# Eight offsets instead of four in each register load, on TensorE and VectorE, in a graph network kernel

### What is the reference?

```python
def _L0_gnn_ref(x, values, row, col):        # message stage and its sums
    msgs = values[:, None] * x[col]
    out = jax.ops.segment_sum(msgs, row, num_segments=N_NODES)
    return out
...
def _gcn_conv(x, src, dst, W, b):            # twice: both convolutions
    ...
    h = x * (deg_out ** (-0.5))[:, None]
    h = h @ W
    m = jax.ops.segment_sum(h[src], dst, num_segments=N)
    return m * (deg_in ** (-0.5))[:, None] + b
...
x = x + _L0_gnn_ref(_layernorm(x, axis=-1), edge_weight, src, dst)
x = x + _L0_ffn_ref(_layernorm(x, axis=-1)[None], ...)[0]
x = x + _L1_gnn_ref(_layernorm(x, axis=-1), ...)
x = x + _L1_ffn_ref(_layernorm(x, axis=-1)[None], ...)[0]
```

### Which lines change?

Every `table_offsets` on TensorE and VectorE in these stages reads eight values instead of four. In the message stage TensorE reads the eight offsets of the next eight items at the end of the round before, instead of four ahead of each half. In the convolutions TensorE still reads the count of needed blocks once for four items, and its eight offsets six items ahead instead of four offsets three items ahead; VectorE reads eight in front of every eighth item.

```diff
--- before.py
+++ after.py
@@ -1269,8 +1269,8 @@
 
             def s_quad(q, end):
 
-                if q % 2 == 0 or q == EARLY:
-                    n = min(4 - 2 * (q % 2), NPR - 2 * q)
+                if q % 4 == 0 or q == EARLY:
+                    n = min(8 - 2 * (q % 4), NPR - 2 * q)
                     offs[2 * q:2 * q + n] = table_offsets(DVE_, ROW_SA[:, 2 * q:2 * q + n], (T - 1) * (D + 1))
                 if q + 1 < end and not by_act(q + 1):
                     s_onehots(q + 1)
@@ -1417,12 +1417,12 @@
 
                 v.memset(GC[:, :, D:D + 1], 1.0).then_inc(z("conv_one"), 1)
                 for i in range(NI):
-                    if i % 4 == 0:
-                        offs = table_offsets(DVE_, ROW_D[:, i:i + 4], (T - 1) * (D + 1))
+                    if i % 8 == 0:
+                        offs = table_offsets(DVE_, ROW_D[:, i:i + 8], (T - 1) * (D + 1))
                     v.wait_ge(z(f"{tag}_mm"), i + 1)
                     if i:
                         v.wait_ge(z("conv_add"), CONV[tag] * NI + i)
-                    acc = ACCf[:, bass.ds(offs[i % 4], D + 1)]
+                    acc = ACCf[:, bass.ds(offs[i % 8], D + 1)]
                     v.tensor_tensor(acc, acc, ps[i % 8][:, 0:D + 1], ALU.add).then_inc(z("conv_add"), 1)
                     if side is not None and i % 8 == 6:
                         next(side, None)
@@ -1743,15 +1743,17 @@
                 pe.matmul(bank[:, 5 * T:9 * T], TRIB[:, 2, :], fours[:, 0:4 * T], start=False, stop=True,
                           skip_group_check=True).then_inc(z("m_rank"), 1)
 
-            def messages(n, h):
-
-                offs = table_offsets(PE_, ROW_D[:, 8 * n + 4 * h:8 * n + 4 * h + 4], (T - 1) * D)
+            def places_of(n):
+                return table_offsets(PE_, ROW_D[:, 8 * n:8 * n + 8], (T - 1) * D)
+
+            def messages(n, h, offs):
+
                 pe.wait_ge(z("m_oht"), 8 * n + 4 * h + 4)
                 for k in range(4):
                     i = 8 * n + 4 * h + k
                     if i >= 3:
                         pe.wait_ge(z("m_row"), i - 2)
-                    pe.matmul(ps[i % 3][:, 0:D], OHT[:, i % 8, :], XNf[:, bass.ds(offs[k], D)], start=True, stop=True
+                    pe.matmul(ps[i % 3][:, 0:D], OHT[:, i % 8, :], XNf[:, bass.ds(offs[4 * h + k], D)], start=True, stop=True
                               ).then_inc(z("m_mm"), 1)
 
             def sorted_sum(q):
@@ -1770,16 +1772,19 @@
             ranks(0)
             pe.wait_ge(*norms("ln0", "norm", NCH))
             pe.wait_ge(z("rows_set"), 1)
+            offs = places_of(0)
             for n in range(NB8):
                 if n + 1 < NB8:
                     ranks(n + 1)
-                messages(n, 0)
+                messages(n, 0, offs)
                 quads = range(quads_by(n - 1), quads_by(n))
                 for q in quads[:1]:
                     sorted_sum(q)
-                messages(n, 1)
+                messages(n, 1, offs)
                 for q in quads[1:]:
                     sorted_sum(q)
+                if n + 1 < NB8:
+                    offs = places_of(n + 1)
                 if n in ROW_AT:
                     r = ROW_AT.index(n)
                     pe.wait_ge(z("pair_diag"), r + 1)
@@ -1880,20 +1885,25 @@
             def item_products(tag):
 
                 pe.wait_ge(z("conv_one"), CONV[tag] + 1)
+                def needed(i):
+                    return pe.value_load(ROW_N[:, i // 4:i // 4 + 1], min_val=1, max_val=NBLK)
+
                 def places(i):
-                    return (pe.value_load(ROW_N[:, i // 4:i // 4 + 1], min_val=1, max_val=NBLK),
-                            table_offsets(PE_, ROW_C[:, i:i + 4], (UC - 1) * (D + 1)))
-                after = places(0)
+                    return table_offsets(PE_, ROW_C[:, i:i + 8], (UC - 1) * (D + 1))
+                need, after = needed(0), places(0)
                 for i in range(NI):
+                    if i % 8 == 0:
+                        offs = after
                     if i % 4 == 0:
-                        need, offs = after
                         pe.wait_ge(z(f"{tag}_landed"), need)
                     if i % 4 == 1 and i + 3 < NI:
-                        after = places(i + 3)
+                        need = needed(i + 3)
+                    if i % 8 == 2 and i + 6 < NI:
+                        after = places(i + 6)
                     pe.wait_ge(z("conv_oh"), CONV[tag] * NI + i + 1)
                     if i >= 8:
                         pe.wait_ge(z("conv_add"), CONV[tag] * NI + i - 7)
-                    pe.matmul(ps[i % 8][:, 0:D + 1], OHP[:, i % OHR, :], GCf[:, bass.ds(offs[i % 4], D + 1)],
+                    pe.matmul(ps[i % 8][:, 0:D + 1], OHP[:, i % OHR, :], GCf[:, bass.ds(offs[i % 8], D + 1)],
                               start=True, stop=True).then_inc(z(f"{tag}_mm"), 1)
```

### What did one profiled run look like?

How to read it: one execution, slowest core, us unless ns; L and a number is a source line. 1 busy time by engine, 2 the same in 40 slices (tenths; PEclk the granted TensorE clock), 3 DMA queues, 4 the chain that set the end, 5 groups by cost and what they waited for, 6 DMA issues and landing times.

```text
span 5765.3 us, 62185 instructions
## 1 busy us (share of the span) xinstructions
PE 3768.6 (65%) x13653; PEld 2779.9 (48%) x13653; DVE 2212.5 (38%) x6146; ACT 1943.3 (34%) x4711; POOL 2837.1 (49%) x2838
## 2 busy tenths in 40 slices
PE   1555556777699799999355555555655555555568
PEld 0333335555488588888233333333433333333457
DVE  8443344565465511111233332333433333333741
ACT  5323332222255322222333333333433333333521
POOL 0666665555500133333366666666266666666013
PEclk9776778998897899999666666666766767766769
DMA  2333335666597344444433333333233333333212
GB/s 77 107 107 104 107 108 172 199 199 200 179 298 230 116 111 110 110 111 110 138 91 91 91 89 92 90 91 91 82 91 91 91 90 92 91 90 90 81 41 32
DMA packets 322626, 660.18 MB, mean 115 GB/s; under 512 B 60683, under 2 KB 142923, under 8 KB 322150
## 3 DMA queue, kind: packets, MB, share of 16 engines
q0 software_dynamic: 148960, 365.25, 21.7%
q1 hardware_dynamic: 173318, 290.95, 16.6%
HBM read 488.94 MB, written 174.87 MB: 115 GB/s over the span
## 4 chain that ended last, share of the span: by engine, by line
PE 21%; issue 15%; DVE 6%; another core or an unknown queue 4%; ACT 2%; DVEq 2%; DMA 1%; SPq 1%; POOLq 0%; ACTq 0%; POOL 0%
PE bank L1896 17%; DVE reg_b L1426 3%; PE bank L1843 2%; PE bank L1854 1%; ACT reg_a L838 1%; PE bank L1815 1%; DVEq L322 1%; ACT reg_a L848 1%; DVE small L909 1%; DVEq L1426 0%; PE bank L1877 0%; DMA conv_rows<-work 0%; DVEq L1424 0%; DVE work L1632 0%
## 5 line engine op out<-in xcount | busy, mean ns | idle before, releaser
L1896 PE MATMUL bank<-work,reg_a 128*128 x3520 | 1346.2, 534 | 1160.8 <-issue 897.7
L688 POOL DMA_INDIRECT work<-conv_rows,tables x1662 | 1572.3, 946 | 969.7 <-issue 479.7
L1896 PEld LDWEIGHTS bank<-work,reg_a 128*128 128x128 f32 x3520 | 849.7, 262 | 1657.2 <-issue 1531.2
L1426 DVE TENSOR_TENSOR reg_b<-reg_b,bank 128x257 f32 x1760 | 743.7, 423 | 1675.4 <-PE bank L1896 557.1
L649 POOL DMA_INDIRECT messages<-work,small x880 | 887.3, 1008 | 554.7 <-ACT work L759 264.4
L1754 PE MATMUL bank<-reg_b,reg_a 128*128 x1760 | 612.2, 486 | 489.0 <-issue 256.9
L848 ACT ACTIVATE reg_a<-reg_a,ones 128x512 f32<-128x512 f32 x440 | 316.0, 718 | 1515.5 <-PE bank L1896 741.3
L759 ACT ACTIVATE work<-bank,tables 128x256 f32<-128x256 f32 x880 | 399.1, 474 | 1061.3 <-PE bank L1754 635.4
L1754 PEld LDWEIGHTS bank<-reg_b,reg_a 128*128 128x128 f32 x1760 | 370.7, 234 | 698.6 <-issue 657.3
L838 ACT ACTIVATE reg_a<-iota,tables 128x128 f32<-128x128 f32 x1760 | 562.6, 391 | 44.3 <-DVEq L1563 13.1
L670 POOL DMA_INDIRECT residual_rows<-work,slot_t x112 | 178.2, 1591 | 477.9 <-DVE work L1384 308.2
(11 more groups left out here) (372 smaller groups left out, 3795.9 us busy)
## 6 DMA issues: line engine op xcount, KB each, us to landing
reg_b<-messages SPq DMA_DIRECT2D x290, 258.0 KB
reg_a<-in_L_ffn_W_dram SPq DMA_DIRECT2D x56, 1024.0 KB, 5.4
work<-messages SPq DMA_DIRECT2D x128, 258.0 KB, 3.5
reg_a<-item_rows SPq DMA_DIRECT2D x110, 256.0 KB
work<-conv_rows,tables POOLq DMA_INDIRECT x1662
b_rows<-messages SPq DMA_DIRECT2D x96, 258.0 KB
messages<-work,small POOLq DMA_INDIRECT x880
conv_rows<-work SPq DMA_DIRECT2D x14, 896.0 KB, 4.0
```

The lines of the kernel that those rows point to most:

```text
L688: g.indirect_dma_start(GC[:, u, 0:D], None, table, bass.IndirectOffsetOnAxis(ap=BSRC[:, b_:b_ + 1], axis=0)).then_inc(z(f"conv_in{u // 4}" ...
L1426: v.tensor_tensor(acc, acc, ps[i % 8][:, 0:D + 1], ALU.add).then_inc(z("conv_add"), 1)
L1896: pe.matmul(ps[i % 8][:, 0:D + 1], OHP[:, i % OHR, :], GCf[:, bass.ds(offs[i % 4], D + 1)], start=True, stop=True).then_inc(z(f"{tag}_mm"), 1)
```

### How long did it take before?

| | us |
|---|---|
| median of 3 runs | 5764.89 (5764.66 to 5777.4) |
| the profiled execution's own time | 5766.95 |
| its span in the profile | 5765.3 |
| TensorE busy | 3768.6 (65%) |
| GpSimd busy | 2837.1 (49%) |
| VectorE busy | 2212.5 (38%) |
| ScalarE busy | 1943.3 (34%) |

### What was predicted before the run?

It took GpSimd's gathers, and how far TensorE and VectorE keep up, to pace the convolutions. About 20 us from VectorE's exposed loads, against a small fixed part saved per load, summed to +14 us: 5779 us, range 5740 to 5825.

### Did it help?

Run time went up by 0.62%.

With eight offsets in a load the kernel takes 5799.03 us (median of 10 runs, 5782.55 to 5823.82) against 5764.77 us (10 runs, 5760.44 to 5777.4): ratio 1.0062, 95% interval 1.0044 to 1.0079, slower. The profiled execution took 5792.51 us, its span is 5790.9 us, 25.6 us more than the span before.

A forecast was written before the change was run, and what follows sets the result against it.

The forecast's parts named there:

- the direction: Whole kernel: chances 0.44 of slower, 0.31 of within 0.3% and 0.25 of faster.
- What a load costs: Register loads: about 232 ns a value and almost no fixed part, so eight take about 1.9 us in one piece.
- The count of loads saved: Loads on TensorE and VectorE: a small fixed part saved in each of some 505, set against the loss.
- What of it shows on VectorE: Convolutions and sums: 1.48 us exposed by eight against 1.10 us for two fours, 108 us of VectorE's queue.
- the share of loads on the chain of waits: VectorE's loads: 58 us of 313 us exposed lie on the chain, under a fifth, so 108 us becomes about 20 us.
- TensorE's longer loads: TensorE's bursts: longer pieces may open gaps, but gathers hide most of them; no size given.
- The other side: Loads have fixed latency, values nearly free; half the exposed chain loads and some of TensorE's go: about 5735 us; faster 0.25.

### Why the direction was right and the place and size of the loss were not

**The main cause.** VectorE's loads of eight in the late sums, the 126 quads left when the message stage is over, slow the kernel. With these loads alone, 31 of eight values, the kernel took 1.0056 (1.0043 to 1.007) of the time before, the whole change 1.0062 (1.0044 to 1.0079); with eight in the message stage's products alone it took 0.9996, in both convolutions alone 0.9997, in the sums beside the message stage alone 0.998. In the late sums TensorE needs about 1.74 us for each quad (eight matmuls) and is the bound: it was busy 188.8 of 190 us in the kernel before. VectorE makes the one-hot matrices of every second quad (ScalarE those of the others) while TensorE works on the quad between. A load of 1.83 us ahead of them, together with the two additions in between, outlasts that quad; with a load of 0.95 us this seldom happens. The weight loads' wait for the one-hots rose from 4.5 us (10 times) to 22.3 us (26 times), and the stage from 239.2 to 258.1 us. With these loads alone the wait was 23.1 us and the stage 256.9 us; with the same loads one quad earlier in the program the wait was 14.8 us, the stage 247.2 us, and the kernel 16.5 us faster.

**What a load costs: right.** The prediction took about 232 ns for a value and almost nothing for a load, and 1.9 us for eight. Measured: 293 ns for one, 506 ns for two, 947 ns for four and 1827 ns for eight on VectorE (the single one on TensorE), 1927 ns for eight on TensorE. Fewer loads won next to nothing since the values were the cost. The count of loads saved was low: some 505 were put in the sum, and 614 went (330 on TensorE, 284 on VectorE). The Trainium skill, "Runtime: NRT & Kernel Launch", section on instruction fetch mechanics, puts a register load at about 200 ns a register even in bulk, there for registers read from HBM; these loads read SBUF, and their slope, 220 ns from four to eight on VectorE, is near it.

**What of it shows on VectorE: right as a stall, but not as a cost.** The prediction had 1.48 us exposed by a load of eight against twice 0.55 us for four. The trace of the whole change shows it in the convolutions: where the additions (L1426) follow one another, the one behind a load has a gap of 1.64 us in front, the others 0.20 us, so 1.44 us are exposed.

```profile
3505.36 0.42 DVE L1426 TENSOR_TENSOR reg_b<-reg_b,bank 128x257 f32 x1 [1.64 <-PE bank L1906]
3505.98 0.42 DVE L1426 TENSOR_TENSOR reg_b<-reg_b,bank 128x257 f32 x1 [0.20 <-DVE reg_b L1426]
```

From there the prediction went over to a sum: 0.38 us for each eight, times 285, times the share of loads on the chain of waits, under a fifth. That step failed, for two reasons. The share was read from a chain that begins at 2777 us and so holds no load of the message stage's sums. And one share for all loads does not price them: what a stall costs hangs on how much work the engine that waits for it still has. In the convolutions 220 loads of eight on VectorE, for which the prediction had 84 us of queue time and most of its 20 us, moved the time by -0.03% (-0.15 to +0.09%). In the late sums 31 loads, 12 us of extra exposure by that sum, gave 18 us in their stage. That the convolutions took it because TensorE may be eight banks ahead there, and GpSimd's gathers set the pace (2501.2 us from first to last before, 2499.0 us with these loads), is argued and not tested by itself.

**TensorE's longer loads: right that they cost nothing.** With 110 of them in the message stage alone the ratio was 0.9996 (0.9985 to 1.0008), with 220 in the convolutions, beside VectorE's, 0.9997 (0.9985 to 1.0009).

**The size.** The forecast was 5779 us, +14 us, and the measured time is 5799 us, +34 us, within the range of 5740 to 5825 us. The term that was mis-sized is VectorE's: 18.9 us came in the late sums, for which a share by count of loads (31 of 285) would give 2 us. That the total came out slower, as forecast, was in good part luck: most of the forecast loss lay in the convolutions, where none was found.

**The other side.** The rival, about 5735 us if a load has a fixed latency and its values are nearly free, is ruled out by the durations.

**What stays open.** The traces show 18 to 19 us in the late sums; the medians differ by 34 us with the whole change and by 24 us with the late sums alone (32 us by the ratio). Between 6 and 15 us are thus in no stage that a trace singles out. The last scatter of the message stage came between 1554.5 and 1575.3 us, 21 us apart, in the traces of four kernels that are alike up to there, so one trace of each can't tell. Why sums that load two at a time delay the message stage by 64 us was not found, nor why eight beside it are 0.2% faster (0.998, 0.9967 to 0.9994); both speak against carrying the lead argument into that stage untested. And 8 us of the late sums' loss stay when the load is moved: TensorE's weight loads then still wait for VectorE's one-hots 30 times, 14.8 us in all against 4.5 us before the change. That this wait is what stays is read from one trace and not from a run of its own; no run moved the load further ahead.

### What carries over to other kernels?

Price a stall by the lead of the engine that waits for it, which is the work it can still do meanwhile, and not by the stall's length times its share of the chain: the same load of 1.83 us cost nothing in the convolutions, with eight banks of lead, and over half a microsecond each in the late sums, where TensorE had one quad of 1.74 us left. See also from where on the chain of waits runs; here it left out the stage that lost. Before loads are merged, see whether their duration grows with the number of values; if it does, merging only makes the stall longer. If a long stall must be, put it right behind something the bounding engine needs and as far as possible ahead of the next such thing; here one quad earlier gave back 16.5 us.

### What was not expected of the hardware?

A register load's duration is nearly proportional to its values, with no more than some 70 ns of its own: 506, 947 and 1827 ns for two, four and eight on VectorE. While the message stage ran beside them the same loads took longer, a median of 1058 ns for four before the change and 2047 ns for eight after it. Two at a time instead of four, with nearly the same total load time, made the kernel 0.66% slower, in its trace all of it beside the message stage; no reading of the traces here explains it.
